# One mask row per attention head compared by GpSimd instead of by VectorE or ScalarE

## The diff under test

Row 9 of even heads and row 10 of odd heads is no longer written by VectorE; GpSimd writes it with the same comparison. GpSimd starts it when TensorE has used that row of the preceding head and VectorE has made the first PSUM sum of the preceding head (`comb`). VectorE waits for it before the pair's AND. VectorE's rows fall from three and four a head to two and three; ScalarE's stay as they were.

```diff
-    ON_DVE = ((4, 9, 13), (4, 7, 10, 13))
+    ON_DVE = ((4, 13), (4, 7, 13))
+    ON_POOL = (9, 10)
...
-    STEPS_ACT = [NT * h - STEPS_DVE[h] for h in range(H + 1)]
+    STEPS_ACT = [NT * h - STEPS_DVE[h] - h for h in range(H + 1)]
...
+            pool.wait_ge(factors, 10)
+            for h in range(H):
+                j = ON_POOL[h % 2]
+                pool.wait_ge(s1_loaded[h % 2], 16 * (h // 2 + TG))
+                if h > 0:
+                    pool.wait_ge(g_used, NT * (h - 1) + j + 1)
+                    pool.wait_ge(comb, (GROUPS + 1) * (h - 1) + 1)
+                pool.tensor_scalar(gm[j], s1row[h % 2][:, :], neg_s2[:, j, h:h + 1], SEVEN_BITS, ALU.is_gt, ALU.mult).then_inc(on_pool, 1)
...
-                    if j in ON_DVE[h % 2]:
+                    if j in ON_DVE[h % 2] or j == ON_POOL[h % 2]:
                         continue
...
+                        elif j == ON_POOL[hh]:
+                            dve.wait_ge(on_pool, h + 1)
```

More of the change, by code:

```diff
@@ L335, in gat_moe_kernel @@
         pair_masked = sem("pair_masked")
-        group_done, group_read, on_dve = sem("group_done"), sem("group_read"), sem("on_dve")
+        group_done, group_read, on_dve, on_pool = sem("group_done"), sem("group_read"), sem("on_dve"), sem("on_pool")
         comb, comb_done = sem("comb"), sem("comb_done")
```

## The computation

```python
seq = (x @ W_seq).reshape(N, H, DH)
score1 = jnp.einsum('nhd,d->hn', seq, a1)
score2 = jnp.einsum('nhd,d->hn', seq, a2)
scores = score1[:, :, None] + score2[:, None, :]
scores = jax.nn.leaky_relu(scores, negative_slope=ALPHA)
scores = scores + (1.0 - adj)[None, :, :] * MASK_VAL
attn = jax.nn.softmax(scores, axis=-1)
hidden = jnp.einsum('ihj,jhd->ihd', attn, seq).reshape(N, D_IN)
```

## Where the time went without the edit

| what | value |
|---|---|
| time, median of 3 runs | 1106.05 us |
| time of the profiled execution | 1106.2 us |
| span of the profiled execution | 1104.5 us |
| TensorE matmul busy, of the span | 997.4 us (90%) |
| VectorE busy | 755.2 us (68%) |
| ScalarE busy | 685.2 us (62%) |
| GpSimd busy | 92.6 us (8%) |
| VectorE comparisons (L984), count and mean | 56, 1278 ns |
| ScalarE mask rows (L737), count and mean | 200, 1988 ns |
| TensorE idle before L1343, and of it behind VectorE's AND (L996) | 29.6 us, 20.8 us |

### Its profile

One profiled execution on the slowest core, in us unless ns is written; L12 is line 12 of the kernel. 1 busy time (PEld: TensorE's weight loads), 2 busy tenths in 40 slices (PEclk: granted clock), 3 DMA queues, 4 the chain that ended last, 5 costly groups with the idle time before them and its releaser, 6 DMA issues.

```text
span 1104.5 us, 38289 instructions
## 1 busy us (share of the span) xinstructions
PE 997.4 (90%) x17310; PEld 830.7 (75%) x17310; DVE 755.2 (68%) x1116; ACT 685.2 (62%) x763; POOL 92.6 (8%) x97
## 2 busy tenths in 40 slices
PE   4997789898999999998967974999999999999996
PEld 2566789898989999998944663766776777677674
DVE  6996899999999999999959987322332333233232
ACT  4897999999898989898637762322232232223221
POOL 5320000000000000000022201000100010010000
PEclk9898999999999999999979975999999999999999
DMA  7783353434353534344237756873500010053000
GB/s 291 244 302 125 116 190 119 170 132 170 117 188 118 192 118 175 136 154 156 77 146 240 259 140 253 339 306 151 209 26 20 21 40 21 21 219 146 20 11 20
DMA packets 41923, 162.88 MB, mean 147 GB/s; under 512 B 6816, under 2 KB 7072, under 8 KB 33696
## 3 DMA queue, kind: packets, MB, share of 16 engines
q1 hardware_dynamic: 38576, 150.41, 37.8%
q0 software_dynamic: 3184, 10.02, 2.9%
HBM read 117.53 MB, written 42.88 MB: 145 GB/s over the span
## 4 chain that ended last, share of the span: by engine, by line
PE 42%; DMA 4%; DVE 4%; issue 3%; POOL 0%; ACT 0%; SPq 0%; DVEq 0%; POOLq 0%; ACTq 0%
PE psum L1457 16%; PE psum L1469 15%; PE psum L1404 3%; PE psum L1343 2%; DMA wsp<-wall 2%; PE psum L1344 2%; DMA wall<-wsp 1%; PE psum L1356 1%; PE psum L1410 1%; DMA xg<-x_dram,from_now 1%; PE psum L1437 1%; PE psum L1397 1%; PE psum L1389 1%; DVE wall L1025 1%; DVE x_now L1050 0%
## 5 line engine op out<-in xcount | busy, mean ns | idle before, releaser
L737 ACT ACTIVATE gm<-s1row,steep_bias 128x2048 int8<-128x2048 f32 x200 | 382.2, 1988 | 21.4 <-PE psum L1344 18.9
L1343 PE MATMUL psum<-bda,gm 128*128 128x99 bf16 x4096 | 328.3, 210 | 29.6 <-DVE gm L996 20.8
L1343 PEld LDWEIGHTS psum<-bda,gm 128*128 128x128 fp8e4 x4096 | 322.2, 98 | 29.1 <-DVE gm L996 23.7
L1344 PE MATMUL psum<-bdt,gm 128*128 128x66 f16 x3072 | 250.6, 195 | 0.8 <-issue 0.8
L1344 PEld LDWEIGHTS psum<-bdt,gm 128*128 128x128 fp8e4 x3072 | 243.9, 99 | 0.0
L1457 PEld LDWEIGHTS psum<-xgT,wall 128*128 128x128 f16 x3648 | 208.4, 99 | 8.6 <-POOLq L638 3.2
L1457 PE MATMUL psum<-xgT,wall 128*128 128x128 f16 x3648 | 210.0, 221 | 3.9 <-POOLq L638 2.7
L809 ACT ACTIVATE hid<-psum,b_all 128x128 f32<-128x128 f32 x304 | 86.9, 368 | 194.0 <-PE psum L1457 193.5
L1469 PE MATMUL psum<-wall,hidT 128*128 128x512 f16 x912 | 202.9, 379 | 0.0
L1469 PEld LDWEIGHTS psum<-wall,hidT 128*128 128x128 f16 x912 | 87.8, 98 | 98.8
L1214 DVE SCALAR_TENSOR_TENSOR y_sb<-psum,b_all 128x512 f32<-128x512 f32 x19 | 13.1, 691 | 161.0 <-PE psum L1469 161.0
(11 more groups left out here) (208 smaller groups left out, 1111.3 us busy)
## 6 DMA issues: line engine op xcount, KB each, us to landing
stage<-in_L_ffn_w_dram SPq DMA_DIRECT2D x32, 1024.0 KB, 7.6
wall<-wsp SPq DMA_DIRECT2D x16, 2048.0 KB, 12.6
wsp<-pre_hl SPq DMA_DIRECT2D x48, 512.0 KB, 3.7
adj_in<-in_adj_dram SPq DMA_DIRECT2D x16, 1024.0 KB, 5.7
s1row<-s_dram SPq DMA_DIRECT2D x14, 1024.0 KB, 4.7
wsp<-wall SPq DMA_DIRECT2D x16, 512.0 KB, 15.7
x_in<-in_x_dram SPq DMA_DIRECT2D x16, 256.0 KB, 6.0
px<-in_x_dram SPq DMA_DIRECT2D x16, 256.0 KB, 3.0
```

Of the source, the lines that this page charges most:

```text
L737: act.activation(gm[j], s1row[h % 2][:, :], ACT.Relu, bias=steep_bias[:, j, h:h + 1], scale=STEEP).then_inc(step_ready, 1)
L1343: pe.matmul(sums[:, it, 0:WB], gm[j][:, it * P:(it + 1) * P].bitcast(fp8), src_a[:, j, :], start=False, stop=(j == NT - 1), skip_group_che ...
L1344: ins = pe.matmul(sums[:, it, WB:WB + WD], small[:, it * P:(it + 1) * P].bitcast(fp8), src_t[:, j, :], start=False, stop=(j == NT - 1), sk ...
```

## A guess before measuring

The prediction took VectorE as the fullest engine in the heads, and all three at about 26 us a head after the change. A gain of 14 us less 5 us of holds, about 9 to 10 us, gave 1096.5 us, between 1088 and 1112.

## Measured

Slower: a run takes 3.6% more time than it did.

The changed kernel takes 1146.33 us, the median of four runs (1145.94 to 1147.4), against 1106.62 us for the kernel before beside it. It is slower by the ratio 1.0365, 95% interval 1.0346 to 1.0383.

A forecast was written before the change was run, and what follows sets the result against it.

The forecast's parts named there:

- The two engines do get in each other's way: GpSimd beside VectorE in the heads: one waits for the other's instruction; L1050 takes 1.41 us, 0.69 at its shortest.
- PSUM sums pass unhindered: VectorE's sums in each head: they read PSUM, so GpSimd's row was placed beside them, for 2.7 us.
- The row was also in time: GpSimd's row in each head: VectorE needs it only some 8 us later, so the result is in time.
- for 2048 elements with one input I estimate 3 us, between 2.3 and 5.2: GpSimd's new comparison: its length, estimated from L619's 1.30 us for 512 elements with two inputs.
- holds VectorE for about 0.3 us a head, 5 us in all: VectorE behind the PSUM sums: an instruction of 3 us on GpSimd outlasts the 2.7 us of sums.
- length less what the sums hide: VectorE's hold in each head: GpSimd's 3 us set against 2.7 us of PSUM sums, about 0.3 us.
- at most about 0.9 us a head of the 1.27, or 14 us: The heads: the gain expected from taking one comparison off VectorE, as the three engines wait for each other.
- VectorE was the fullest engine: The heads before the change: VectorE works 27.1 us of about 28.1 a head, TensorE 26.3, ScalarE 25.9.
- GpSimd takes the full 5.2 us: Slower case: VectorE held 2.5 us a head against 1.27 saved, 1124 us; slower by over 0.5% had chance 0.20.

## Afterwards

### Why the prediction was wrong

I forecast 1096.5 us (1088 to 1112) and 1146.33 us were measured: the wrong side, and 34 us outside the range.

**The main cause of the measured outcome.** GpSimd's comparison is one instruction of 7.16 us, and it keeps the comparison that VectorE issues meanwhile waiting until 0.20 us before its end. It begins right behind the first PSUM sum; the sums hide 2.1 to 5.2 us of it, and the comparison behind them is held for the rest, taking 5.72 us in place of 1.28 in eight of the fifteen later heads and 3.09 to 6.09 us in the others. With the first head that is 61.8 us of holds against 20.4 us of comparisons saved: 41.4 us net, and the heads grew by 41.6 us. Four runs isolate it. With the row left out from the third head on the kernel took 1101.46 us; with GpSimd doing a quarter of it, 2.0 us long, nothing was held and it took 1105.48 us; with all of it done but in four instructions it took 1103.42 us; and with GpSimd's instruction shortened by 1.72 us the hold of a comparison shrank by the same 1.72 us and the kernel took 1118.85 us (one run).

**What held.** The two engines do get in each other's way, and PSUM sums pass unhindered (0.56 us each). I had read that from a two-input VectorE instruction of the kernel before, x_now<-z,px of 128x512: the twelve that were issued 0.44 us after a GpSimd instruction of 1.30 us began took 1.41 us, and the four with no GpSimd work beside them 0.69 us. The Trainium skill, GPSIMD Engine Reference, section 1, puts it as SBUF interfaces that GpSimd shares with VectorE, in contention with VectorE instructions in a 2-port mode or with two SBUF inputs. The traces agree: the two-input AND took up to 5.55 us in place of 1.22, and the comparison up to 6.09 us in place of 1.28; that this one runs in a 2-port mode no trace here says. The row was also in time: in no trace does VectorE wait for GpSimd.

**The step that failed: "for 2048 elements with one input I estimate 3 us, between 2.3 and 5.2".** This is the length of GpSimd's instruction. It was 7.16 us, outside even the bound. I took it from a two-input product on GpSimd, 512 elements in 1.05 to 1.30 us, and thought that one input less would make it cheaper. But that product has one operation on f32 tensors, and this one has two operations, a scalar for each partition and an int8 result. At the same 512 elements it took 2.00 us. The second operation alone is 1.72 of the 7.16 us; which of the rest makes the remaining 5.43 us wasn't tried, but even with one operation and one input the row took more than four such products (5.2 us). By the Trainium skill, GPSIMD Engine Reference, section 4.1, one-input work on GpSimd runs at roughly line rate; the measured 7.16 us against VectorE's 1.28 us don't bear that out for this form.

**The term that followed from it: "holds VectorE for about 0.3 us a head, 5 us in all".** This is what VectorE loses by waiting for GpSimd. It was 3.9 us a head (57.8 us over fifteen) and 61.8 us in all. The rule by which I made it, length less what the sums hide, was right for one long instruction to 0.2 us: 6.96 less 2.51 is 4.45 us. It isn't general. With the row in two halves of 3.70 us a comparison issued 2.51 us after the first one's start wasn't held, and GpSimd's half took 4.68 us instead.

**The gain: "at most about 0.9 us a head of the 1.27, or 14 us".** This is what one comparison less on VectorE should bring, and it was too large as well. With the row left out from the third head on, heads from there on took 27.6 us on average where they took 28.0 us: 0.4 us of the 1.28 us arrived. VectorE then waited 16.8 us for TensorE's groups where it had waited 4.5 us. VectorE was the fullest engine, but only by 2.8% of the stretch over TensorE and by 4.1% over ScalarE (409.75, 397.90 and 392.29 of 425 us), and most of such a saving came back as waits.

**The other side: "GpSimd takes the full 5.2 us", to 1124 us.** This was the rival that I gave for a slower kernel. It named the mechanism that decided, but gave it a length from the wrong instruction. The run with a GpSimd instruction of 5.43 us ended at 1118.85 us, so the way from length to time was about right.

### What to carry to other kernels

Before work goes to GpSimd beside a busy VectorE, get the duration of that very form of instruction (operations, types, scalar), not of another one by its element count; for one long instruction, its length less what VectorE spends on PSUM meanwhile is about what VectorE loses each time. If it must run there, cut it into pieces: the same row cost 61.8 us of holds in one instruction, 13.8 us in two and 11.4 us in four. In this kernel, where three engines are within a few per cent of each other, a net loss on the fullest one arrived whole (61.8 - 20.4 = 41 us, measured 40; with the one-operation instruction 12 us, measured 12 in one run). A net gain arrived for a third or less: with the row left out from the third head on 18 us became 5.0 us, with the row in quarters 20.4 - 11.4 = 9 us became 3.0 us (1.4 to 4.9 by the interval), with the row in halves 7 us became 1.4 us.

### What the hardware showed that I had not expected

A hold isn't simply as long as the other engine's instruction. GpSimd's 7.16 us row let a VectorE comparison in 6.96 us after its start, 0.20 us before its end, in all fifteen heads where that one was issued 2.1 us or more after it. A two-input instruction issued within 0.9 us got in at 4.4 us, and ran beside GpSimd for the last 2.7 us. In pieces of 1024 elements (3.70 us) a comparison issued within 0.31 us got in at 0.91 us, one issued at 2.9 to 3.1 us at 3.50 us, and one issued at 2.5 us wasn't held at all, but lengthened GpSimd's piece by 0.98 us. So the moment counts.

The form seems to count too. With a whole row every instruction that got in at 6.96 us was a comparison, and every one that got in at 4.4 us had two inputs. In one head of the kernel in which GpSimd started before the sums a two-input instruction had got in at 4.4 us, and a comparison issued behind it at 5.05 us waited until 6.96; in another head, behind another such instruction, a two-input one issued at 5.11 us ran in its usual 1.2 us. That is one pair of heads, and what decides between the moments no run here shows.

The wait also runs the other way. GpSimd's pieces of 2.0 us stretched to 5.1 us: a piece that came while VectorE was busy waited for one or two of its instructions, 3.1 us at most. It then got in although VectorE's instructions followed without a gap, and held the next one by up to 0.46 us. I had expected four pieces to hold VectorE as long as one instruction does.
